# Attention rounds of a graph network: row weighting on VectorE, flags widened four chunks at a time, the state scan one step later

## The edit

ScalarE's four weighing operations per chunk and its copy of the weights out of PSUM go; VectorE does one operation per chunk and reads the weights from PSUM. The two decay operations per chunk become one per four chunks (flags) and one per four chunks (start values, written straight from PSUM), and the indices are copied once for four chunks. The scan, the turning back and the storing come one step later. DMAs are joined: one-hot matrices of four chunks in one, edge features of two chunks in one, stored states of two chunks in one, flags of four chunks as one row of 2048 bytes per partition instead of four of 512. The last, incomplete group has its own lag.

```diff
 def fetch_att(c, s, n):
...
-                    sp.dma_start(sel[:, v, 0:EC].bitcast(u8), onehots[one(c)].rearrange("a p e -> (a p) e"))\
-                        .then_inc(q.in_ready[v].sem, 16)
+                    if s % GC == 0:
+                        sp.dma_start(sel_a[:, s:s + m, :].bitcast(u8), onehots[of_chunks(c, m)].rearrange("u p e -> p u e"))\
+                            .then_inc(q.sel_ready[gs_].sem, 16)
...
-                    wait(sp, (q.weighted, c - UA + 1))
-                    sp.dma_start(xe_a[:, s, :].rearrange("p (j f) -> p j f", f=KA)[:, :, D:D + DE],
-                                 edge_rows[cols(c, EC), :].rearrange("(j p) f -> p j f", p=P))\
-                        .then_inc(q.edge_ready[s].sem, 16)
+                    if s % 2 == 0:
+                        wait(sp, (q.weighted, c - UA + 2))
+                        sp.dma_start(xe_a[:, s:s + 2, :].rearrange("p u (j f) -> p (u j) f", f=KA)[:, :, D:D + DE],
+                                     edge_rows[of_chunks(c, 2, EC), :].rearrange("(k p) f -> p k f", p=P))\
+                            .then_inc(q.edge_ready[s // 2].sem, 16)
...
 # ScalarE
-                def weigh(c, s, n):
-                    gs_, o = s // GC, (s % GC) * TC
-                    wait(act, (q.weight_out, n * NS + gs_ + 1), (q.turned, c - V + 1))
-                    for j in range(TC):
-                        last = nc.scalar.activation(weighted[:, s % V, j * KA:(j + 1) * KA],
-                                                    xe_a[:, s, j * KA:(j + 1) * KA], ACT.Copy,
-                                                    scale=weight[:, gs_, o + j:o + j + 1])
-                    last.then_inc(q.weighted.sem, 1)
+                def factors(c, s, n):
+                    if not group(c, s, n):
+                        return
+                    g, gs_, m = group(c, s, n)
+                    wait(act, (q.near_ready, 16 * (g + 1)), (q.st_ready, GC * (g - NS + 1)))
+                    nc.scalar.activation(decay[:, gs_, :, :].rearrange("p u (j e) -> p (u j) e", e=P)[:, 0:m, 1:P],
+                                         near_a[0:KA, 0:m * P].rearrange("p (j e) -> p j e", e=P)[:, :, 1:P],
+                                         ACT.Copy).then_inc(q.near_out.sem, 1)
...
-                    chunks(act, q.steps, (B + 2, kept), (B + 2, weights), (B + LW, weigh), (B + LW, decays), (0, indices_att),
-                           (B + LW + 3, states_out), (B + LW + 4, store_states), ring=UA)
+                    chunks(act, q.steps, (B + 1, factors), (B + 2, group_weights), (B + 2 + LATE_GROUP, last_weights), (0, indices_att),
+                           (B + LW + 4, states_out), (B + LW + 5, store_states), ring=UA)
...
 # TensorE
-                    chunks(pe, q.steps, (0, query), (2, turn_run), (1, turn_scores), (2, spread_kept), (2, turn_weights),
-                           (LW, turn_weighted), (LW + 2, back), (1, turn_ends), ring=UA)
+                    chunks(pe, q.steps, (0, query), (2, turn_run), (1, turn_scores), (2, group_weights),
+                           (2 + LATE_GROUP, last_weights), (LW + 1, turn_weighted), (LW + 3, back), (1, turn_ends), ring=UA)
...
 # VectorE
+                def weigh(c, s, n):
+                    o = (s % GC) * TC
+                    wait(dve, (q.weight_turned, n * NS + s // GC + 1), (q.turned, c - V + 1))
+                    nc.vector.tensor_tensor(weighted[:, s % V, :].rearrange("p (j f) -> p j f", f=KA),
+                                            xe_a[:, s, :].rearrange("p (j f) -> p j f", f=KA),
+                                            weight_ps[:, o:o + TC].unsqueeze(2).to_broadcast([P, TC, KA]), ALU.mult)\
+                        .then_inc(q.weighted.sem, 1)
...
-                    chunks(dve, q.steps, (2, differences), (0, product), (1, segments), (LW + 1, accumulate),
-                           (1, running), ring=UA)
+                    chunks(dve, q.steps, (2, differences), (0, product), (1, segments), (LW + 2, accumulate),
+                           (LW, weigh), (1, running), ring=UA)
```

More of the change, by code:

```diff
@@ L45 @@
 LW = GC + 1
+LATE_GROUP = (-C) % GC
 B = 4
@@ L166, in gnn_kernel @@
         dst_b = sb("dst_b", [P, 2 * U, EC], i32)
+        decay = dst_b[0:KA, :, :].bitcast(f32).rearrange("p (g u) e -> p g u e", g=NS)
+        near_a = sel[:, :, :].rearrange("p u e -> p (u e)")[:, UA * EC:(UA + GC) * EC]
+        sel_a = sel[:, :, :].rearrange("p u e -> p (u e)")[:, 0:UA * EC].rearrange("p (u e) -> p u e", u=UA)
         tile_same = sb("tile_same", [P, TB, P], f8)
@@ L173, in gnn_kernel @@
             .rearrange("p (b e) -> p b e", b=TB)
-        decay = sb("decay", [KA, V, EC])
         prod = sb("prod", [P, TC * KA])
@@ L182, in gnn_kernel @@
         weight_t = sb("weight_t", [GT, P])
-        weight = sb("weight", [P, NS, GT])
         row_pen = sb("row_pen", [1, 2, T])
@@ L197, in gnn_kernel @@
         hb = sb("hb", [P, U, EC])
+        hb_a = hb[:, :, :].rearrange("p u e -> p (u e)")[:, 0:U * TC * KA].rearrange("p (u f) -> p u f", u=U)
         def bank(n, s):
@@ L297, in __init__ @@
                 C_ = self.steps
-                self.idx_ready = shared("idx_ready", C_)
+                self.idx_ready = shared("idx_ready", NG if kind == ATT else C_)
                 self.turned = shared("turned", C_)
@@ L336, in __init__ @@
                     self.weight_turned = shared("weight_turned", NG)
-                    self.weight_out = shared("weight_out", NG)
                 if kind == ATT:
                     self.rows_ready = [shared(f"rows_ready_a{s_}", 16 * TC * len(range(s_, C, UA))) for s_ in range(UA)]
-                    self.edge_ready = [shared(f"edge_ready_a{s_}", 16 * len(range(s_, C, UA))) for s_ in range(UA)]
-                    self.in_ready = [shared(f"in_ready_a{s_}", 16 * (TC + 1) * len(range(s_, C, U))) for s_ in range(U)]
+                    self.edge_ready = [shared(f"edge_ready_a{s_}", 16 * len(range(2 * s_, C, UA))) for s_ in range(UA // 2)]
+                    self.in_ready = [shared(f"in_ready_a{s_}", 16 * TC * len(range(s_, C, U))) for s_ in range(U)]
+                    self.sel_ready = [shared(f"sel_ready_a{s_}", 16 * len(range(s_, NG, NS))) for s_ in range(NS)]
                     self.pens_ready = [shared(f"pens_ready_{s_}", 16 * len(range(s_, NG, NS))) for s_ in range(NS)]
-                    self.near_ready = [shared(f"near_ready_{s_}", 16 * len(range(s_, NG, NS))) for s_ in range(NS)]
+                    self.near_ready = shared("near_ready", 16 * NG)
+                    self.near_out = shared("near_out", NG)
                 else:
@@ L351, in __init__ @@
                 self.per_step = 2 if kind == MAX else 1
-                self.st_stored = [shared(f"st_stored_{s_}", 16 * self.per_step * uses[s_]) for s_ in range(U)]
+                self.pairs = range(1, U, 2) if kind == ATT else range(U)
+                self.st_stored = {s_: shared(f"st_stored_{s_}", 16 * self.per_step * uses[s_]) for s_ in self.pairs}
                 self.src_stored = [sem(f"src_stored_{r}_{s_}") for s_ in range(V if kind == REL else 1)]
@@ L417, in group, with of_chunks @@
             return n * NS + s // GC, s // GC, (s % GC + 1) * TC
-        def near_att(v, h):
-            return sel[0:KA, v, (1 + h) * EC:(2 + h) * EC]
+        def of_chunks(c, m, k=1):
+            return slice(c * k, (c + m) * k) if isinstance(c, int) else bass.ds(c * k, m * k)
         def cols(c, k=1):
@@ L983, in fetch_near @@
                     gs_, m = s // GC, min(GC, C - c) if isinstance(c, int) else GC
[L984 to L988, removed]
+                    g = n * NS + gs_
+                    wait(sp, (q.near_out, g))
+                    sp.dma_start(near_a[:, 0:m * EC].bitcast(u8),
+                                 flags[of_chunks(c, m), :].rearrange("(o u) e -> o (u e)", o=1).to_broadcast([P, m * EC]))\
+                        .then_inc(q.near_ready.sem, 16)
                 def fetch_att(c, s, n):
@@ L993, in fetch_att @@
                         gs_, m = s // GC, min(GC, C - c) if isinstance(c, int) else GC
-                        tiles_of = slice(c * TC, (c + m) * TC) if isinstance(c, int) else bass.ds(c * TC, m * TC)
                         wait(sp, (q.ref_ready, n * NS + gs_ - NS + 1))
-                        sp.dma_start(pens_sb[0:m * TC, gs_, :], pens[tiles_of, :]).then_inc(q.pens_ready[gs_].sem, 16)
+                        sp.dma_start(pens_sb[0:m * TC, gs_, :], pens[of_chunks(c, m, TC), :]).then_inc(q.pens_ready[gs_].sem, 16)
                     wait(sp, (q.query_ready, c - U + 1))
-                    sp.dma_start(sel[:, v, 0:EC].bitcast(u8), onehots[one(c)].rearrange("a p e -> (a p) e"))\
-                        .then_inc(q.in_ready[v].sem, 16)
+                    if s % GC == 0:
+                        sp.dma_start(sel_a[:, s:s + m, :].bitcast(u8), onehots[of_chunks(c, m)].rearrange("u p e -> p u e"))\
+                            .then_inc(q.sel_ready[gs_].sem, 16)
```

(80 more changed lines are left out.)

2 lines of the change are left out of this document (removed).

## The program it belongs to

```python
q = x @ wq + bq; k = x @ wk + bk; v = x @ wv + bv
e = edge_attr @ we
score = sum(q[dst] * (k[src] + e), -1) / sqrt(64)
a = exp(score - segment_max(score, dst)[dst])
alpha = a / segment_sum(a, dst)[dst]
out = segment_sum(alpha[:, None] * (v[src] + e), dst) + x @ ws + bs
```

## Baseline

| what | before |
|---|---|
| median time | 9865.35 us |
| the profiled execution | 9877.62 us, its span 9875.8 us |
| granted TensorE clock, mean | 0.639 |
| attention gathers (L1095) | 1616, starting from 1339.2 to 4528.0 us |
| products (L1597), one per chunk | 404, mean 558 ns |
| busy over the span | GpSimd 56%, TensorE 40%, VectorE 25%, ScalarE 21% |
| attention, 2222 to 2716 us | 494 us: GpSimd 240.54, TensorE 193.42, VectorE 180.20, ScalarE 160.41 us; DMA share 0.50 |

### Its profile

One profiled execution on the slowest core, in us unless ns is written; L12 is line 12 of the kernel. 1 busy time (PEld: TensorE's weight loads), 2 busy tenths in 40 slices (PEclk: granted clock), 3 DMA queues, 4 the chain that ended last, 5 costly groups with the idle time before them and its releaser, 6 DMA issues.

```text
span 9875.8 us, 123336 instructions
## 1 busy us (share of the span) xinstructions
PE 3908.8 (40%) x23891; PEld 2635.4 (27%) x23891; DVE 2471.4 (25%) x4351; ACT 2032.7 (21%) x6399; POOL 5551.7 (56%) x5874
## 2 busy tenths in 40 slices
PE   2333333343343333345222233444444444444443
PEld 1222223333343333333111112222222222222222
DVE  4333333333333333333222230111111111111112
ACT  1111123333332333333011111111111111111111
POOL 6666644444444444442666655666656666566665
PEclk9999985555555555556555555666656666566666
DMA  4555545555444455554222223333434443343443
GB/s 122 125 127 126 127 91 107 109 109 106 107 95 97 106 108 107 108 107 113 48 50 51 51 48 82 90 90 90 90 78 91 91 91 90 79 91 90 91 91 81
DMA packets 2188612, 925.91 MB, mean 94 GB/s; under 512 B 1608292, under 2 KB 2071724, under 8 KB 2182124
## 3 DMA queue, kind: packets, MB, share of 16 engines
q1 hardware_dynamic: 1080012, 458.65, 19.5%
q10 hardware_dynamic: 921120, 272.38, 12.1%
q0 software_dynamic: 187392, 193.93, 10.5%
HBM read 657.48 MB, written 266.58 MB: 94 GB/s over the span
## 4 chain that ended last, share of the span: by engine, by line
issue 29%; PE 19%; another core or an unknown queue 10%; SPq 7%; DVE 2%; DVEq 1%; ACTq 1%; ACT 1%; DMA 1%; POOL 0%; POOLq 0%
PE ps L1325 6%; PE ps L1400 4%; PE ps L1321 3%; SPq L1004 3%; PE ps L1408 2%; DVEq L374 1%; PE ps L1311 1%; SPq L998 1%; SPq L1006 1%; DVE edges_a L1582 1%; SPq L1000 1%; ACTq L450 1%; DVE st L1564 1%; PE ps L671 1%
## 5 line engine op out<-in xcount | busy, mean ns | idle before, releaser
L1088 POOL DMA_INDIRECT edges_a<-src_table,idx x4040 | 3827.2, 947 | 2468.5 <-issue 1153.6
L1095 POOL DMA_INDIRECT edges_a<-src_table,idx x1616 | 1525.0, 944 | 1625.5 <-ACT weighted L1211 1069.1
L1325 PE MATMUL ps<-sel,win_sb 128*64 128x128 fp8e4 x7272 | 750.7, 263 | 1695.0 <-issue 1694.7
L1564 DVE TENSOR_TENSOR_SCAN st<-pen,st,ps 128x512 f32<-128x512 f32 x300 | 384.0, 1280 | 3277.0 <-remote 2914.4
L1408 PE MATMUL ps<-ident,st 64*128 64x64 f32 (+2 forms) x4444 | 848.6, 339 | 664.8 <-DVE st L1564 340.4
L1408 PEld LDWEIGHTS ps<-ident,st 64*128 64x128 f32 (+2 forms) x4444 | 705.3, 207 | 1075.1 <-issue 1050.4
L1325 PEld LDWEIGHTS ps<-sel,win_sb 128*64 128x64 bf16 x7272 | 400.2, 126 | 2057.5 <-issue 2013.0
L1564 DVE TENSOR_TENSOR_SCAN st<-edges_a,st,ps 64x512 f32<-64x512 fp8e4 x402 | 510.4, 1270 | 1644.8 <-remote 1293.2
L1337 PE MATMUL ps<-win_sb,sel 128*128 128x97 bf16 x4848 | 471.0, 270 | 847.3 <-issue 755.7
L1311 PE MATMUL ps<-ident,edges_a 128*64 128x128 f32 x1616 | 421.3, 416 | 952.8 <-DVE edges_a L1582 613.6
L1165 ACT ACTIVATE hb<-ps 128x256 f32<-128x256 f32 (+1 forms) x808 | 348.4, 431 | 1992.5 <-remote 1021.7
(11 more groups left out here) (202 smaller groups left out, 3346.2 us busy)
## 6 DMA issues: line engine op xcount, KB each, us to landing
states_sum<-hb ACTq DMA_DIRECT2D x1010, 128.0 KB
win_sb<-dst_table SPq DMA_DIRECT2D x1616, 72.8 KB
edges_a<-src_table,idx POOLq DMA_INDIRECT x5656
states_att<-hb ACTq DMA_DIRECT2D x404, 194.0 KB
win_sb<-dst_table ACTq DMA_DIRECT2D x1212, 48.0 KB
win_sb<-dst_table SPq DMA_DIRECT2D x1212, 48.0 KB
dst_b<-in_dst_row SPq DMA_DIRECT2D x50, 1024.0 KB
sel<-onehots SPq DMA_DIRECT2D x303, 128.0 KB
```

The lines of the kernel that those rows point to most:

```text
L1088: pool.indirect_dma_start(rows[:, s, j * D:(j + 1) * D], None, srcs[q.r], bass.IndirectOffsetOnAxis(ap=idx[:, s, j:j + 1], axis=0))\
L1095: pool.indirect_dma_start(xe_a[:, s, j * KA:j * KA + D], None, srcs[q.r], bass.IndirectOffsetOnAxis(ap=idx_a[:, s, j:j + 1], axis=0))\
L1325: last = nc.tensor.matmul(bank(TURNED, s)[h * D:h * D + D, at_j], win_pair(s, j, h)[:, i * D:(i + 1) * D], sel[:, s, h * EC + j * P:h * EC ...
L1564: nc.vector.tensor_tensor_scan(st[0:w, s % V, :], d0, d1, init, op0, op1).then_inc(q.st_ready.sem, 1)
```

## A guess before measuring

The prediction took late issue and slow landing of small transfers as the limit: 1.2 us (weighing) plus 1.3 us (transfers) per four chunks, 0.6 us per chunk, about 240 us over 404 chunks, giving 9625 us, range 9380 to 9850 us.

## Measured

Run time went down by 1.7%.

The changed kernel took 9695.84 us (median of four runs, 9677.1 to 9696.53), the kernel before 9863.1 us in the same comparison. The ratio is 0.9826, 95% interval 0.9809 to 0.9843: 1.7% faster, some 170 us. The profiled executions differ by 200.6 us in their spans (9875.8 and 9675.2), and nearly all of that lies in the attention rounds. This is the line of the gathers in the listing by tile: duration min/median/max in ns, then the first and the last start.

The account below looks back on a forecast made before the run.

Parts of the forecast that it names:

- No engine is full, and bandwidth isn't the limit: Where the change acts, no engine is full; DMA engines are nearly idle at a share of 0.09 in one period.
- Slow landing of small transfers sets the pace: Before products, late issue and slow landing set the pace; one edge load's issue preceded its product by 10.2 us.
- Remote: Trace's word for what VectorE awaits before products, 236.6 of 494 us in the profiled stretch.
- The second chunk of a pair gets its edge features earlier: Edge features come one transfer earlier, shrinking a 7.64 us wait by a sixth, about 1.3 us per four chunks.
- The gather run of twelve breaks up: On GpSimd, a gather now follows each VectorE step, so the run of twelve gathers breaks up; no size given.
- 1.2 us per four chunks from the way between weights and first weighing: ScalarE is on the path only from weights to first weighing, where perhaps 1.2 us per four chunks goes.
- The sum, 0.6 us per chunk or 240 us: 1.2 us from weighing plus 1.3 us from transfers: 2.5 us per four chunks, about 240 us over 404 chunks.
- The rival, gathers too late behind a product and edge loads too late behind a weighing: Gathers wait behind products, SyncE's edge loads for later weighings: 0.3 us per chunk net, about 9985 us; slower 0.13.

## Review

### Why the time fell, and where the prediction was right and wrong

**The main cause.** Before the change GpSimd issued its indirect gathers back to back, mostly in runs of twelve and four, and from the fifth gather of a run on the other engines were held up: VectorE had 3.6 instructions per 1.25 us between runs, 0.4 at the fifth gather, a short revival at the sixth to eighth, and 0.04 to 0.07 at the ninth to twelfth. What VectorE stood waiting for was mostly TensorE's signal that a chunk's query was done, which came late: 188 of its 243 waits of more than 1 us before a product, 1576 of 1795 us, ended with a change of the query's semaphore that came more than 1 us after the end of the query's last matmul. That the unbroken run is the cost was shown by adding nothing but work: four small fills by GpSimd ahead of each chunk's gathers, which cut nearly every run to four, brought the kernel before to 0.9512 of its time, and the waits behind late changes to 20 us.

The change goes at this in two ways, and a kernel with only one of them gained as much as its 1.7% (0.9826) or more. It moves the weighing behind a product in VectorE's order, so that the buffers of rows, which release the gathers, come free one per product, and most runs shrink to eight: with a single added wait that holds the gathers of chunk c until the scores of chunk c-3 exist, and nothing else changed, the kernel before ran at 0.9822 (waits behind late changes are still 1589 us there, so that it gains by its shorter runs is argued, not shown). It also leaves fewer DMAs and instructions to issue: with the weighing back on ScalarE and all the rest of the change kept, the runs of twelve were back, and the kernel ran at 0.9767. How the change's own 167 us divide between the two isn't shown, and they don't add up: with the weighing on ScalarE and the added wait the ratio was 0.9733.

**No engine is full, and bandwidth isn't the limit.** Right. DMA share rose from 0.50 to 0.61 and VectorE's busy time from 180 to 229 us of 494 while the kernel got faster.

**Slow landing of small transfers sets the pace.** Wrong, and this is the step that failed. The 10.2 us between an edge load's issue and its product were taken for the transfer. Its packets had ended within 0.4 us of the issue, and the wait for it passed 1.3 us after it; the product then stood 8.7 us in the wait for its query, whose matmuls had ended and whose semaphore changed only after GpSimd's run of gathers, 0.08 us before the product. "Remote" was taken for the end of a DMA; here all 170 waits of more than 1 us before products that bear this name ended with a change of the query's semaphore. The late issue of SyncE's transfers, the other half of the step, was there (7.8 us for four loads deep in a run, 1.9 us just ahead of it), but it is another effect of the same runs and not what these products waited for. That the DMA engines were idle at a share of 0.09 was right, and should have spoken against slow transfers.

**The second chunk of a pair gets its edge features earlier.** Wrong. With the edge features alone loaded one chunk at a time again, the changed kernel kept its ratio (0.9821 against 0.9826). The sum's 1.3 us per four chunks for it had no source there.

**The gather run of twelve breaks up.** Right, and it is one of the two things that can carry the result, though the sum gave it no price. It broke only to eight (63 runs of 8, 11 of 12 and 11 of 4 in the first round, where 43 of 12 and 43 of 4 had been): a chunk's four gathers last 4.7 us, a product comes every 7 us or so but unevenly, and two chunks are often free together.

**1.2 us per four chunks from the way between weights and first weighing.** No run shows it. The single wait gave as much as the whole change with all of ScalarE's operations in place, and with the weighing back on ScalarE, and all the rest of the change kept, the kernel ran at 0.9767, faster than the change and than the change with edge features loaded one chunk at a time (0.9821), which ran beside it. So with the rest of the change in place, moving the weighing to VectorE costs some 0.5%.

**The sum, 0.6 us per chunk or 240 us.** Measured were 167 us in all, 0.41 us per chunk; in the two profiled executions the gathers' span fell by 191.5 us, 0.47 us per chunk. The direction and roughly the size held, but by luck: both terms of the sum were priced on waits that the runs don't bear out, and what did the work, the broken runs and the fewer instructions, had no term.

**What each part is worth** depends on the others. Moving one-hot matrices, edge features and stored states one chunk at a time again cost 0.15% (0.9841) where the weighing is on VectorE and the runs are mostly of eight, and 1.7% (0.9939 against 0.9767) where it is on ScalarE and the runs are of twelve. That fits one shortage which both aids relieve, what has to be issued while GpSimd's gathers hold the streams up, but it isn't shown that this is why they don't add. From 0.9939, with only the decay, index and flag operations joined and the scan later, moving the weighing to VectorE brought it to 0.9841.

**The rival, gathers too late behind a product and edge loads too late behind a weighing.** It didn't outweigh the gain, and neither of its two waits shows a cost. Rows were gathered long before use: the median from the end of a chunk's gathers to its product (by place in the group of four) was 15 to 23 us before and still 10 to 14 us after. Loading the edge features one chunk at a time changed nothing (0.9821). The 0.5% that the weighing on VectorE costs has no shown cause.

**Open.** What the gathers and the other engines share isn't shown. The records tell that TensorE's semaphore changes come late, by 9.7 us before the product that stood 8.7 us in its wait, and that plain register moves of SyncE start 0.70 us or a small multiple apart; as the ends of matmuls are modelled, they don't tell whether TensorE finished late or only its signal came late, nor whether that and SyncE's slow steps have one cause. The Trainium skill, "SBUF — State Buffer", the box on DVE and DMA under "SBUF: two separate sides", says that a DMA issued from GpSimd can be starved of its descriptors by certain VectorE operations; here the gather stayed at 944 to 948 ns in every kernel, and the disturbance ran from the gathers to the other engines. The Trainium skill's "Perfetto Trace Analysis", section "DMA Instruction — SWDGE (GPSIMD)", puts the reported end of such a DMA where its descriptors are written, not where the data is moved; the trace agrees: in the kernel with four fills products started 1.7 to 3.5 us (medians by place in the group of four) after the reported end of their chunk's last gather, and the profile names that DMA as what released most of those that waited.

### What to carry to other kernels

Where GpSimd issues many indirect gathers, look at how long its unbroken runs are before anything else: let them be released a few at a time, by a wait on an event that comes evenly, or by a little work between them, and try it first, since it is a line or a few (in this kernel one wait gave 1.8%, four fills 4.9%). When several engines sit idle at once and wake together, and small instructions start at an even, slow beat, look past the releaser's name: compare the time at which the awaited semaphore changed with the end of the instruction that raises it. If the change is late, shortening the transfer or the operation that looked late won't help by its own length. Price such a change in the kernel it will run in: the same joined transfers were worth 1.7% with runs of twelve and the weighing on ScalarE, and 0.15% with runs of eight and the weighing on VectorE.

### What the runs showed of the hardware that was not expected

- Deep in a run of indirect gathers (944 ns each, one every 1.25 us) SyncE took 7.8 us for four DMA issues that take 1.9 us outside it, its instructions starting 0.70 us or a small multiple apart, and VectorE stood 8.7 us in a wait for TensorE's semaphore, which changed 9.7 us after the end of the matmul that raises it. The query's semaphore changed later than 1 us after its matmul in 188 of 243 waits of the kernel before, and in 4 of the kernel with four fills.
- In the first four gathers of a run VectorE kept going (2.5 to 3.8 instructions per 1.25 us, 3.6 between runs). A break of 1.9 us ahead of every four was enough to let the others keep up at 6.65 us per chunk; with 3.2 us GpSimd's own work set 7.9 us.
- Adding 1616 fills of some 0.19 us to GpSimd, 404 x 1.9 us with what surrounds them, made the kernel 493 us faster.
